# mLSTM preparation: three row transfers on another queue, and the experts' low halves in pieces

## The edit

GpSimd's three transfers of less_gain3 are issued by ScalarE, behind its three of gain3 and ahead of the activation eguard. The low halves of the three large expert tiles (128 x 1152 each) are made in two pieces each: pieces 0 to 2 behind the first three subtractions of qT2, piece 3 ahead of the wait for the logarithm, pieces 4 and 5 and the router's small tile (piece 6) at the end.

```diff
+        def expert_low(v, dve, part):
+            n, half = divmod(part, 2)
+            raw, hi, lo = expert_halves(later)[n]
+            dve.wait_ge(later["moe_hi"], n + 1)
+            if n < 3:
+                width = raw.shape[1] // 2
+                raw, hi, lo = (a[:, width * half:width * half + width] for a in (raw, hi, lo))
+            v.scalar_tensor_tensor(out=lo, in0=raw, scalar=W_UP, in1=hi, op0=ALU.mult,
+                                   op1=ALU.subtract).then_inc(later["moe_lo"], 1)
...
@@ gpsimd
             g.tensor_scalar(less_gain3[:], gain3[:], -1.0, 0.0, ALU.mult, ALU.add).then_inc(gain_parts, 1)
-            pool.wait_ge(gain_parts, NSPLIT + 1)
-            for part in range(NSPLIT):
-                pool.dma_start(rows_of(rowW, 3 * NSPLIT + part, 1), less_gain3[:, part]).then_inc(old_gain_in, 16)
@@ scalar
                 act.dma_start(rows_of(rowW, NSPLIT + part, 0), gain3[:, part]).then_inc(gain_in, 16)
+            act.wait_ge(gain_parts, NSPLIT + 1)
+            for part in range(NSPLIT):
+                act.dma_start(rows_of(rowW, 3 * NSPLIT + part, 1), less_gain3[:, part]).then_inc(old_gain_in, 16)
             act.wait_ge(guard_psum, 1)
@@ vector
                                 ALU.subtract).then_inc(qlo_ready, 1)
+                if t < 3:
+                    expert_low(v, dve, t)
...
                                    op1=ALU.add).then_inc(abs_ready, 1)
+            expert_low(v, dve, 3)
             dve.wait_ge(soft_ready, 2)
...
-            for n, (raw, hi, lo) in enumerate(expert_halves(later)):
-                dve.wait_ge(later["moe_hi"], n + 1)
-                v.scalar_tensor_tensor(out=lo, in0=raw, scalar=W_UP, in1=hi, op0=ALU.mult,
-                                       op1=ALU.subtract).then_inc(later["moe_lo"], 1)
+            for part in range(4, 7):
+                expert_low(v, dve, part)
```

## The program it belongs to

```python
def _mlstm_head(q, k, v, ig, fg):
    S, DH = q.shape
    log_fg = jax.nn.log_sigmoid(fg)
    cs = jnp.concatenate([jnp.zeros((1, 1), q.dtype), jnp.cumsum(log_fg, axis=0)], axis=0)
    fg_mat_full = cs - cs.T
    ltr = jnp.tril(jnp.ones((S, S), bool))
    log_fg_matrix = jnp.where(ltr, fg_mat_full[1:, 1:], -jnp.inf)
    log_D = log_fg_matrix + ig.T
    max_log_D = jnp.max(log_D, axis=-1, keepdims=True)
    D = jnp.exp(log_D - max_log_D)
    qk = q @ (k.T / jnp.sqrt(jnp.asarray(DH, q.dtype)))
    C = qk * D
    normalizer = jnp.maximum(jnp.abs(C.sum(-1, keepdims=True)), jnp.exp(-max_log_D))
    return C / (normalizer + EPS) @ v
...
def expert_step(acc, ws):
    g, u, d, c = ws
    inter = jax.nn.silu(x_flat @ g) * (x_flat @ u)
    return (acc + inter @ d * c[:, None], None)
```

## The kernel as it stood

| | |
|---|---|
| time, median of 3 runs | 501.37 us (499.88 to 504.27) |
| the profiled execution | 501.86 us, span 500.0 us |
| busy: PE, DVE, ACT, POOL | 407.3, 387.2, 353.8, 290.1 us |
| the preparation in the trace | about 325.8 to 349.9 us |
| the loop | from 349.9 us |
| granted TensorE clock, 350 to 375 us | 0.50 of full speed |

### Its profile

How to read it: one execution, slowest core, us unless ns; L and a number is a source line. 1 busy time by engine, 2 the same in 40 slices (tenths; PEclk the granted TensorE clock), 3 DMA queues, 4 the chain that set the end, 5 groups by cost and what they waited for, 6 DMA issues and landing times. The chain is left out here.

```text
span 500.0 us, 14898 instructions
## 1 busy us (share of the span) xinstructions
PE 407.3 (81%) x5687; PEld 315.1 (63%) x5687; DVE 387.2 (77%) x931; ACT 353.8 (71%) x674; POOL 290.1 (58%) x337
## 2 busy tenths in 40 slices
PE   6677879999999999999998574670787139999996
PEld 5456758888888888888886431360565124666664
DVE  7896876888889888898888599965677677666665
ACT  3985867999898998999884477840999146645553
POOL 3656687577675877667442737033799411666652
PEclk9759999999999999999999955755555557999999
DMA  8402500000000000000000060022300000000000
GB/s 211 134 1 67 121 3 2 3 3 3 3 0 0 3 2 1 0 1 1 5 3 1 4 169 0 0 85 33 87 3 1 1 1 1 1 2 23 22 22 22
DMA packets 20463, 13.08 MB, mean 26 GB/s; under 512 B 10580, under 2 KB 17644, under 8 KB 20404
## 3 DMA queue, kind: packets, MB, share of 16 engines
q1 hardware_dynamic: 19384, 11.48, 9.0%
q0 software_dynamic: 464, 0.57, 0.6%
q10 hardware_dynamic: 556, 0.23, 0.2%
HBM read 6.64 MB, written 1.05 MB: 15 GB/s over the span
## 5 line engine op out<-in xcount | busy, mean ns | idle before, releaser
L1133 POOL TENSOR_TENSOR gprob<-gprob 128x512 f16<-128x512 f32 x64 | 76.3, 1208 | 54.8 <-ACT gprob L1436 54.5
L2501 POOL TENSOR_TENSOR inter<-inter 128x512 f16<-128x512 f32 x30 | 34.7, 1157 | 23.7 <-ACT inter L2553 23.7
L1436 ACT CAST gprob<-gprob 128x512 f16<-128x512 f32 x64 | 38.0, 617 | 14.0 <-DVE gprob L1523 14.0
L1523 DVE SCALAR_TENSOR_TENSOR gprob<-psG,prob 128x512 f32<-128x512 f32 x64 | 41.0, 683 | 6.2 <-issue 3.7
L1515 DVE TENSOR_REDUCE negmax<-aux 128x4 bf16<-128x512 f32 x64 | 41.6, 682 | 2.2 <-PE aux L1248 1.5
L2236 POOL TENSOR_TENSOR cmat<-cmat 128x512 f16<-128x512 f32 x32 | 35.8, 1157 | 9.7 <-ACT cmat L2320 9.7
L2546 ACT ACTIVATE act_g<-psEG 128x512 f32<-128x512 f32 x32 | 19.1, 597 | 30.7 <-PE psEU L2668 30.2
L2631 DVE TENSOR_TENSOR prod<-act_g,psEU 128x512 f32<-128x512 f32 x32 | 22.0, 687 | 23.4 <-ACT act_g L2546 23.3
L1417 ACT ACTIVATE qT<-aux,biasT 128x128 f32<-128x128 f32 x124 | 35.4, 373 | 5.0 <-PE aux L1225 5.0
L1460 ACT ACTIVATE prob<-psS 128x512 f32<-128x512 f32 x64 | 34.9, 602 | 4.6 <-PE psS L1266 4.5
L1293 PE MATMUL psV<-vx,gprob 128*128 128x65 f16 x768 | 34.1, 194 | 4.5 <-issue 2.0
(11 more groups left out here) (368 smaller groups left out, 1181.3 us busy)
## 6 DMA issues: line engine op xcount, KB each, us to landing
kS<-ctxT SPq DMA_DIRECT2D x16, 128.0 KB, 2.6
qS<-qT SPq DMA_DIRECT2D x24, 64.0 KB, 2.2
out_dram<-x_sb SPq DMA_DIRECT2D x4, 256.0 KB, 2.3
raw<-in_L_xattn_Wq_dram SPq DMA_DIRECT2D x1, 512.0 KB, 10.6
raw<-in_L_xattn_Wk_dram SPq DMA_DIRECT2D x1, 512.0 KB, 8.7
raw<-in_L_xattn_Wv_dram SPq DMA_DIRECT2D x1, 512.0 KB, 6.8
raw<-in_L_xattn_Wo_dram SPq DMA_DIRECT2D x1, 512.0 KB, 6.2
w<-in_L_ffn_w_dram SPq DMA_DIRECT2D x2, 256.0 KB, 3.0
```

The source lines that it names most:

```text
L1133: nc.gpsimd.tensor_tensor(side(gprob2[:, pair, 1], z), side(gprob[:, pair], z), side(gprob2[:, pair, 0], z), ALU.subtract).then_inc(gplo_r ...
L1436: nc.scalar.copy(side(gprob2[:, pair, 0], z), side(gprob[:, pair], z)).then_inc(gphi_ready, 1)
L1523: v.scalar_tensor_tensor(out=side(gprob[:, pair], z), in0=psG[z][:], scalar=1e-6 * G_UP, in1=side(prob[:, pair], z), op0=ALU.max, op1=ALU. ...
L2501: nc.gpsimd.tensor_tensor(inter2[:, ring, 1], inter[:, ring], inter2[:, ring, 0], ALU.subtract).then_inc(lo_ready, 1)
```

## On the chip

Change in run time: -0.39%.

| | before | after |
|---|---|---|
| time, median of 20 runs each | 501.23 us | 498.71 us (497.67 to 500.34) |
| ratio | | 0.9961, 95% interval 0.9949 to 0.9974 |
| span of the profiled execution | 500.0 us | 495.9 us |

The kernel is 0.4% faster: 0.9961 of 501.23 us is 1.95 us less, and the interval of the ratio reaches from 1.3 to 2.6 us. The two medians by themselves differ by 2.52 us, which lies inside that interval. The forecast was 498.2 us.

What follows compares the result with a forecast made beforehand. GpSimd's transfer landing was taken to hold the preparation's end; moving it frees 4.1 us, of which waiting for rows leaves some 3: 501.4 - 3.2 = 498.2 us, between 495.9 and 500.9.

Steps and rivals of the forecast that it cites:

- GpSimd's landing closes the stage: End of the mLSTM preparation: GpSimd cannot leave before its own transfers land, holding the stage about 4 us beyond VectorE's last work.
- The rival in which VectorE's tail closed the stage: End of preparation, posed with the follow-ups: four low halves hold it; transfers alone 1.000, pieces alone 0.995 to 0.996; no chance given.
- The rival of the hardware queues' backlog: The 4 us gap before the loop is the hardware queues' own backlog, lengthened by three transfers: 502.6 us; no separate chance.
- The delay by the pieces: Among the qT subtractions on VectorE: three pieces of 0.67 us delay the gates and all behind them by 0.7 us.
- The fourth piece: On VectorE: fits into the 0.72 us in which VectorE waits for ScalarE.
- The end of the stage: End of the mLSTM preparation: closes at 345.5 us instead of 349.6; ScalarE's row transfers end near 345 with eguard.
- VectorE's end: VectorE's last work in the mLSTM preparation: ends at 344.3 us after the change, against 345.7 before.
- the rows' landing: Before the loop's second item: the rows it waits for land near 349.0 us in place of 351.95.
- The first exponents: Loop's first item, b = 0: can start near 346.8 us.
- The second: Loop's second item, b = 1: waits for rows that land near 349.0 us in place of 351.95.
- the 3.2 us forecast: Whole kernel: of 4.1 us at the stage's end some 3 are left, taken as 3.2 us off 501.4.

## Afterwards

### Why the prediction was right, and where it was not

Times "after the square root" are counted from ScalarE's square root of rstd, the start of the dependent work of the mLSTM preparation, because the two profiled executions differ by 1.21 us ahead of it. b is the tile of the mLSTM loop; b = 1 is the first that needs the negated rows.

**The cause.** The kernel is faster because GpSimd no longer issues transfers at the end of the mLSTM preparation. In this kernel the stage does not end before GpSimd's own transfers have landed, though no engine waits for their semaphore there: before, the last of its three row transfers landed at 349.3 us and the loop's first instruction came at 349.89. A run of the new kernel with one spare GpSimd transfer of 32 KB, whose result nobody uses, began its loop 0.52 us behind that transfer's landing; with 1.18 MB in it, issued in the same 0.59 us, the landing came 3.3 us later and the loop began 0.56 us behind it. Nothing like it holds for the transfers of ScalarE and SyncE: in the new kernel the loop begins at 344.46 us, and TensorE waits for ScalarE's rows until 348.69; with the less_gain rows left out the loop begins at 346.43 of that trace, and TensorE waits for SyncE's less_peak rows until 349.57. This step, that GpSimd's landing closes the stage, was forecast and holds. Which instruction at the end of GpSimd's program does the waiting, the traces don't show.

**The rival in which VectorE's tail closed the stage.** The low halves are VectorE's last work in the preparation, and this rival has them hold the stage. With the transfers moved alone, low halves whole and at the end, the kernel took 498.67 us against 500.68 (ratio 0.9968); with the pieces alone it took 501.64 us (1.0026) and its loop began where it had before (23.34 us against 23.39 after the square root of the layer norm), though VectorE was done 6.2 us ahead. The gain comes from the transfers alone. The pieces give nothing here: with the low halves whole and at the end, b = 1 of the loop started even 0.45 us earlier (22.95 against 23.40 us after the square root), and the next stage 0.44 us earlier, because the rows were sent 0.41 us earlier.

**The rival of the hardware queues' backlog**, in which the gap would have stayed and 502.6 us come out, is refuted as the cause of the hold: a spare GpSimd transfer alone brings the hold back, and without any the loop begins while ScalarE's rows still travel. It was half true one step on: TensorE did meet the rows' landing, at b = 1.

**The delay by the pieces was over-sized.** The prediction counted 0.7 us for three pieces among the subtractions of qT2. The matmuls of the gates started 8.09 us after the square root before and 8.50 after: 0.41 us. A piece lasts 0.75 us, but neighbours on VectorE overlap, and the next subtraction starts 0.67 us behind a piece (329.80 and 330.47 us). The first two pieces fitted wholly into VectorE's waits: the third subtraction starts 6.48 us after the square root in both kernels. Only the third piece delayed anything. The fourth piece, put into the wait for the logarithm, added 0.01 us (the cumulative sum starts 11.83 us after the square root before and 12.25 after).

**The end of the stage was right.** It was put at 345.5 us in place of 349.6, 4.1 us earlier, with ScalarE's transfers and its activation eguard as the last work. Counted from the square root the loop's first transfer came 4.2 us earlier. ScalarE does close the stage now: eguard ends at 343.87 us, 0.59 us ahead of the loop, and with ScalarE's three less_gain transfers left out the loop begins 0.70 us sooner (18.47 against 19.17 us after the square root). VectorE's end was put at 344.3, which is not the sum of its own terms (345.7 plus 0.7, less four pieces of 0.67, is 343.7); it came 17.15 us after the square root, 343.65 counted from the old one. Nothing hung on it.

**The term that was mis-sized is the rows' landing.** The first exponents were to start near 346.8 us, which is 20.3 after the square root, and started at 19.64, 0.7 us earlier. The second were to start at 349.0 us, 22.5 after it, 2.95 us sooner than before; they started at 23.40, 2.05 sooner. That 0.9 us is nearly all that lies between the 3.2 us forecast (the sum took 3.2 where the row gives 2.95) and the 2.17 us of the traces (1.95 us by the ratio). The total stayed inside the range. That 498.71 us lies only 0.5 us from the forecast of 498.2 is in part luck: the gain, which is what was predicted, was 1.95 us by the ratio, or 2.17 in the traces, for a forecast of 3.2.

Two runs show where it went. The loop's own stacks of qS, which SyncE sends as soon as the loop begins, now start while the less_gain rows still travel; when SyncE waits for the rows first, b = 1 starts 0.55 us sooner. The prediction had read the landing, near 349.0 us, off the old kernel, whose packets on SyncE's queue ended near 348.4, and had not asked what the earlier start of the loop would send beside the rows. And the rows themselves are slow: ScalarE is done issuing them at 343.55 us, and b = 1, for which they are the last thing awaited, starts at 348.69, 5.1 us later. With the less_gain rows and the wait for them left out, b = 1 and the next stage start 1.8 us sooner than with the whole change, and the kernel reached 0.9926 of before, 1.75 us below it by the ratios and 1.0 by the medians: of 4 us freed at the stage's end, b = 1's wait for the rows took 2 back. Why the rows take so long without the stacks beside them stays open.

### What to carry to other kernels

In a program built like this one, a stage that ends with all engines meeting does not end before the landing of GpSimd's last transfer, even when no engine needs the data; late transfers belong on ScalarE or SyncE, which left theirs in flight here, so that the consumer's own semaphore makes the only wait. Look for it where the first instruction behind a stage comes a constant time (here 0.5 to 0.6 us in four kernels) after a GpSimd landing and well after every engine's last work. The distance alone is no sign: in the new kernel the loop begins 0.59 us after ScalarE's last activation. Then sum the gain at the first consumer that really waits for the data, and not at the stage's end: here 4.2 us of earlier start became 2.1, and a spare transfer that held the loop's start back by 1.2 us again left the next stage where it was (77.44 against 77.48 us after the square root).

### What the runs showed of the hardware that was not expected

A GpSimd transfer of 32 KB in 128 pieces of 256 bytes took 3.9 us from issue to landing beside the row traffic of the other queues, and the last of three took 5.8 us; one of 1.18 MB took 7.2 us. The Trainium skill, "DMA: Bandwidth & Descriptors", section on the anatomy of one DMA, fits such a transfer with 2.0 us plus the bytes divided by 436e3; as an estimate from that page this gives 2.1 and 4.7 us. Here both took 1.8 us or more beyond it, with other queues at work; no run here shows them alone.

The large transfer also stalled the others. ScalarE took 3.30 us to issue its three less_gain rows instead of 2.18 with the small one, SyncE 2.87 us for less_peak instead of 2.14, and between 345 and 347 us the hardware queues moved 15 packets in all, where the run with the small transfer moved 506 in the same window. The queues of the run with the large one in this window, q0 being GpSimd's:

```profile
q0 software_dynamic: 55, 0.40, 47.8%
q1 hardware_dynamic: 15, 0.00, 0.8%
```
